# A two-layer graph network on one core: three output chunks open in the first batch, and the first dense step inside the last batch's last chunk

## The chip, the cores and the metric

One core of one Trainium2 chip. The metric is the device time of the whole program on that core in microseconds (us), as the median of the runs. PE is TensorE, ACT is ScalarE, DVE is VectorE, POOL is GpSimd and SP is SyncE, which here only issues transfers.

## The reference

B = 8 graphs of N = 2048 nodes with D = 256 features, H = 1024 hidden features, all in float32. `adj` is symmetric where it is zero but not in its values. LN is a layer norm without weights.

```python
# layer 0
d = (sum(adj, -1) + 1e-5) ** -0.5
s = einsum('bni,io->bno', x, weight)
x = LN(x + einsum('bnm,bmo->bno', d[:, :, None] * adj * d[:, None, :], s) + bias)
# layer 1
agg = epsilon * x + einsum('bnm,bmd->bnd', adj, x)
h = einsum('bnd,dh->bnh', agg, W1) + b1
h = silu(h * rsqrt(mean(h * h, -1) + 1e-6) * rms_weight)
x = LN(x + einsum('bnh,hd->bnd', h, W2) + b2)
```

## The kernel before

The kernel has two halves, each a program block with a barrier between them: `aggregate` (from L143) and `dense` (from L1060). Within each, every engine has one function that writes its whole instruction stream by hand in nested loops; semaphores order the engines against each other. So what an engine does next is fixed by the code, and a wait of one instruction holds up all that stand behind it on that engine.

**Precision.** Every float32 operand of a large product is split into a high half (a cast by ACT) and a low half (what is left, a subtraction by DVE or POOL). A product is then three matmuls or less: high by high, high by low, low by high.

**`aggregate`.** For each batch `b` there are eight chunks `c`. Chunks 0 to 3 are layer 0's aggregation for 512 output nodes each, 4 to 7 are layer 1's. A chunk has eight units `u`; a unit takes two of the 16 source tiles of 128 nodes. Its name is (c,u). For a unit, ACT casts 128x1024 of the transposed adjacency `at` to `unit_hi` (L570), DVE (L796) or, by a table, POOL (L701) subtracts to `unit_lo`, and PE does eight matmuls with `unit_hi` (L1043) and four with `unit_lo` (L1053), all of 512 columns, into two banks. There are three `unit_hi` buffers, so the casts run up to three units ahead of PE. `at` is made by DVE from row tiles of `adj` (L771). While a batch runs, the tiles of the next are loaded, summed and transposed between its units, each into the place of one that is no longer needed.

Layer 0 needs the degrees. ACT sums each row tile (L527); for each group of four tiles PE folds the sums (`fold_group`, L997), DVE reads them (`find_group`, L806), POOL raises them to the power of -0.5 (`invert_group`, L723), and ACT and DVE scale and split the features (`split_x`, L554 and L783, tile `feat`). After a chunk `j` of layer 0, ACT and DVE split its result `agg` (`split_agg`, L586 and L827), PE multiplies it with `w0` (`times_w(j)`, L1012 and L1018), DVE adds the residual and takes statistics (`add_up`, L893 to L899), POOL finds the factor of the norm, DVE normalises (L907) and ACT and DVE split the new features (`split_x1`, L561 and L789). The degrees of the next batch are summed within the running one: its tiles 0 to 7 when they come in as row tiles, and its tiles 8 to 15, the *node tiles*, from a load of their own, one after another, into `sum_rows` (`load_nodes`, SP, L434; `sum_nodes`, ACT, L544). A table sets at which units they stand, another one in the first batch. The load of the first node tile waits for the transpose of the running batch's last tile, each further load for the sum before it, and the next batch's row tiles in `sum_rows` for the last of these sums.

**The first batch** starts with nothing in place, so its order is a list of its own, `FIRST_ORDER`. A *slot* is a place in this list, from 0. The first 16 slots change between units of chunks 0 and 1, as row tiles come in; `transpose_tiles`, `sum_tiles`, `find_group` and `split_group` stand between the slots by hand.

**`dense`.** 32 steps (m,o), one for 512 nodes, here numbered 0 to 31. Of a step, ACT and DVE split the input (`split_agg`, L1207 and L1321), PE makes eight blocks of 128 hidden features with six matmuls each with w1 (L1435 to L1437), in turn into two banks, and ACT evicts each with its bias (L1246). The squares are made by DVE for the first two steps (L1316), by ACT later (L1235), and added by POOL (L1269); PE sums them over partitions (`sum_squares`, L1407) after block 1 of the next step, spreads the factor (`spread_rms`, L1417) after block 5, DVE scales (L1304), ACT takes Silu (L1214) and casts to `s_hi` (L1218), DVE subtracts to `s_lo` (L1329), and PE multiplies with w2 (L1453, L1455) two steps after the step's own w1 products. POOL adds the bias b2 to the residual (L1292), DVE adds it to the product (L1344) and norms (L1386). SP loads the inputs: `x_in` from `x_scratch`, `agg_raw` from `agg_scratch`, where ACT's queue stored them at the end of each layer 1 chunk. w1 and w2 are loaded and split in chunk 7 of the last batch (L668, L669, L962, L965).

## Time and profile before

| | before |
|---|---|
| median of 3 runs | 2383.58 us (2382.89 to 2384.05) |
| the profiled execution: its time, its span | 2381.47 us, 2379.7 us |
| mean granted clock of TensorE | 0.988 of full speed |
| PE busy | 2279.6 us (96%), 11094 matmuls |
| DVE busy | 1910.2 us (80%), 2903 instructions |
| ACT busy | 1610.4 us (68%), 2621 |
| POOL busy | 1097.5 us (46%), 814 |
| moved by DMA | 315.19 MB, mean 132 GB/s |

Times in rows count from the start of the span. The span leaves out 1.8 us of the execution's time (2381.47 less 2379.7); the profiled execution was 2.1 us below the median. Busy time alone says how much an engine had to do, not when it held up the others.

### The profile page before, as it was taken

What the parts mean: (1) busy time and instruction counts of PE and PEld (TensorE: products, weight loads), DVE (VectorE), ACT (ScalarE), POOL (GpSimd) and SP (SyncE); (2) the same over time, 40 slices, a digit from 0 to 9 for tenths busy, and PEclk for the clock granted to TensorE, in tenths of its full rate; (3) what the DMA queues carried; (4) which work ended last, traced back from release to release, by engine and by line L of the source; (5) the groups of instructions that cost most, each with busy time, mean ns of one, the idle gap of its engine ahead of it and who ended that gap; (6) DMA issues with size and microseconds to landing.
All of it is one profiled execution on the core that took longest, in us unless ns stands there. A gap on an engine that the chain in (4) does not pass through costs nothing. (4 is left out here: it accounts for less than half of the span.)

```text
span 2379.7 us, 32400 instructions
## 1 busy us (share of the span) xinstructions
PE 2279.6 (96%) x11094; PEld 1920.7 (81%) x11094; DVE 1910.2 (80%) x2903; ACT 1610.4 (68%) x2621; POOL 1097.5 (46%) x814
## 2 busy tenths in 40 slices
PE   2799999999999999999999999978999999999997
PEld 1678888888888888888888888867888888888886
DVE  4677878778877778777787787457999999999998
ACT  5567557657657746756756754538888888888884
POOL 1242432433333334334343244236676767676764
PEclk9899999999999999999999999989999999999999
DMA  9669859858867957966965951211121212222121
GB/s 201 144 161 217 186 142 215 198 136 198 209 142 190 231 128 182 230 141 160 234 163 144 238 130 36 86 50 45 54 80 54 75 60 66 68 59 75 54 63 54
DMA packets 170661, 315.19 MB, mean 132 GB/s; under 512 B 30464, under 2 KB 81152, under 8 KB 163328
## 3 DMA queue, kind: packets, MB, share of 16 engines
q1 hardware_dynamic: 165888, 296.34, 52.5%
q10 hardware_dynamic: 4608, 16.78, 1.9%
q8 instruction: 88, 1.44, 0.3%
q14 instruction: 77, 0.63, 0.1%
HBM read 262.68 MB, written 50.33 MB: 132 GB/s over the span
## 5 line engine op out<-in xcount | busy, mean ns | idle before, releaser
L1043 PE MATMUL bank<-unit_hi,feat 128*128 128x512 f32 x4096 | 1020.3, 391 | 21.5 <-ACT unit_hi L570 17.0
L1043 PEld LDWEIGHTS bank<-unit_hi,feat 128*128 128x128 f32 x4096 | 769.8, 189 | 181.7 <-ACT unit_hi L570 18.0
L570 ACT CAST unit_hi<-at 128x1024 fp32r<-128x1024 f32 x512 | 535.1, 1048 | 389.9 <-PE bank L1053 389.0
L796 DVE TENSOR_TENSOR unit_lo<-at,unit_hi 128x1024 fp32r<-128x1024 f32 x368 | 484.4, 1326 | 234.0 <-ACT unit_hi L570 232.5
L701 POOL TENSOR_TENSOR unit_lo<-at,unit_hi 128x1024 fp32r<-128x1024 f32 x144 | 356.3, 2474 | 674.2 <-ACT unit_hi L570 674.2
L1053 PE MATMUL bank<-unit_lo,feat 128*128 128x512 f32 x2048 | 550.1, 390 | 3.1 <-DVE unit_lo L796 2.6
L1053 PEld LDWEIGHTS bank<-unit_lo,feat 128*128 128x128 f32 x2048 | 385.8, 189 | 85.1 <-DVE unit_lo L796 3.3
L1453 PE MATMUL bank<-w2s,s_hi 128*128 128x512 f32 x960 | 340.0, 398 | 0.0
L1269 POOL TENSOR_TENSOR sum_sq<-sum_sq,sq 128x512 f32<-128x512 f32 x224 | 293.1, 1309 | 76.9 <-ACT sq L1235 36.3
L1455 PE MATMUL bank<-w2s,s_lo 128*128 128x256 f32 x960 | 269.5, 281 | 0.0
L1246 ACT ACTIVATE hid<-bank,b_sb 128x512 f32<-128x512 f32 x256 | 176.1, 688 | 96.7 <-PE bank L1437 95.8
L1435 PE MATMUL bank<-agg_in,w1s 128*128 128x512 f32 x512 | 209.3, 409 | 9.4 <-ACT hid L1246 5.1
L1453 PEld LDWEIGHTS bank<-w2s,s_hi 128*128 128x128 f32 x960 | 180.3, 188 | 44.6
L1214 ACT ACTIVATE hid<-hid,rms_sb 128x512 f32<-128x512 f32 x256 | 184.4, 720 | 39.9 <-DVE hid L1304 39.9
L1329 DVE TENSOR_TENSOR s_lo<-hid,s_hi 128x512 fp32r<-128x512 f32 x256 | 192.5, 762 | 21.7 <-ACT s_hi L1218 21.7
L1437 PE MATMUL bank<-agg_in,w1s 128*128 128x512 f32 x512 | 202.8, 396 | 0.0
L1436 PE MATMUL bank<-agg_in,w1s 128*128 128x512 f32 x512 | 201.7, 394 | 0.0
L1455 PEld LDWEIGHTS bank<-w2s,s_lo 128*128 128x128 f32 x960 | 181.3, 189 | 1.2
L1386 DVE TENSOR_SCALAR out<-out,mv,rstd 128x256 f32<-128x256 f32 x128 | 171.5, 1399 | 3.0 <-POOL rstd L1284 2.8
L1304 DVE TENSOR_TENSOR hid<-hid,bank 128x512 f32<-128x512 f32 x256 | 170.3, 675 | 1.5 <-PE bank L1417 1.5
L1218 ACT CAST s_hi<-hid 128x512 fp32r<-128x512 f32 x256 | 159.3, 622 | 8.2
L1292 POOL TENSOR_TENSOR x_in<-x_in,b_sb 128x256 f32<-128x256 f32 x128 | 149.8, 1199 | 0.0
(102 smaller groups left out, 2705.7 us busy)
## 6 DMA issues: line engine op xcount, KB each, us to landing
sum_rows<-adj SPq DMA_DIRECT2D x404, 256.0 KB, 5.0
x_rows<-adj SPq DMA_DIRECT2D x152, 256.0 KB, 7.2
third<-adj SPq DMA_DIRECT2D x148, 256.0 KB, 7.0
feat_x<-x SPq DMA_DIRECT2D x256, 64.0 KB, 4.6
third<-x SPq DMA_DIRECT2D x512, 32.0 KB, 3.5
x_scratch<-x SPq DMA_DIRECT2D x32, 512.0 KB, 6.4
agg_scratch<-agg_rows ACTq DMA_DIRECT2D x32, 512.0 KB, 7.1
agg_raw<-agg_scratch SPq DMA_DIRECT2D x32, 512.0 KB, 4.1
```

What stands on the lines that cost most here:

```text
L570: act.copy(ring_view(unit_hi, b, c, u), at_unit(b, c, u)).then_inc(hi_ready, 1)
L701: pool.tensor_tensor(ring_view(unit_lo, b, c, u), at_unit(b, c, u), ring_view(unit_hi, b, c, u).bitcast(F32), ALU.subtract).then_inc(pool_ ...
L796: dve.tensor_tensor(ring_view(unit_lo, b, c, u), at_unit(b, c, u), ring_view(unit_hi, b, c, u).bitcast(F32), ALU.subtract).then_inc(dve_lo, 1)
L1043: pe.matmul(outs[ob], feat[:, t, part_of, ob * P:(ob + 1) * P], hi[:, tt, :], start=(t == 0 and part_of == 0), stop=False)
L1053: last = pe.matmul(outs[ob], feat[:, t, 0, ob * P:(ob + 1) * P], lo[:, tt, :], start=False, stop=(t == NT - 1))
L1269: pool.tensor_tensor(sum_sq[:, o % 2, :], sum_sq[:, o % 2, :], sq[:, h, :], ALU.add)\
L1329: dve.tensor_tensor(s_lo[:, h, :], hid[:, o % 2, h, :], s_hi[:, h, :].bitcast(F32), ALU.subtract)\
L1435: pe.matmul(bank, w1s[:, 0, k, cols], a_hi[:, k, :], start=(k == 0), stop=False)
L1436: pe.matmul(bank, w1s[:, 0, k, cols], a_lo[:, k, :], start=False, stop=False)
L1437: last = pe.matmul(bank, w1s[:, 1, k, cols], a_hi[:, k, :], start=False, stop=(k == DK - 1))
L1453: pe.matmul(o_ps[t][:, :], s_hi[:, h, cols], w2s[:, h, :, :].rearrange("p s d -> p (s d)"), start=(h == 0), stop=False)
L1455: last = pe.matmul(o_ps[t][:, 0:D], s_lo[:, h, cols], w2s[:, h, 0, :], start=False, stop=(h == HK - 1))
```

## The change

Two things change, in one kernel.

**Start of the first batch.** The first 18 slots take units from three chunks and not two: chunk 2 stands in two banks of its own (4 and 5), and the products with w0 of chunks 0 to 2 use halves of banks 6 and 7. The last tile group (tiles 12 to 15, fourth fold) comes at a later slot, tiles 14 and 15 are transposed for the later chunks within chunk 2, the node tiles are loaded and summed later, and the three chunks' splits, products with w0, sums and norms have tables of their own.

**Start of `dense`.** The two halves become one program block. Each engine's part of `dense` is now a generator; the last batch calls `next(rest)` at fixed units to issue a piece of it. w1 is loaded to another place and split in chunk 5 of the last batch. Step 0's w1 products stand on PE after unit (7,0), its `sum_squares` after (7,2), its `spread_rms` after (7,3). ACT evicts step 0 after the cast of (7,3), and its Silu work stands after the casts of (7,6) and (7,7). w2 is loaded later and split in step 1. Step 1's sum of squares and spread stand behind blocks 3 and 7 of step 2; all later ones stay behind blocks 1 and 5. The low half of a dense input is now made in the place of the raw input, so SP's load of an input waits for the w1 products of an earlier step, for every step.

```diff
+        w1s = nc.alloc_sbuf_tensor_at("w1s", [P, 2, DK, H], F32R, offset=x1_offset)
+        w1_raw = nc.alloc_sbuf_tensor_at("w1_raw", [P, DK, H], F32, offset=sum_offset)
+        third_offset = nc.sbuf_base
+        third = keep("third", [P, QUADS, CH])
+        agg_in = [nc.alloc_sbuf_tensor_at("agg_in0", [P, 2, DK, CH], F32R, offset=third_offset),
+                  in_at("agg_in1", [P, 2, DK, CH], 4, F32R)]
+        agg_raw = [nc.alloc_sbuf_tensor_at("agg_raw0", [P, 2, DK, CH], F32, offset=third_offset)[:, 1, :, :],
+                   in_at("agg_raw1", [P, 2, DK, CH], 4)[:, 1, :, :]]
...
-FIRST_NODE_LOAD_AT = {**NODE_LOAD_AT, (1, 7): [], (2, 1): [9], (2, 3): [], (2, 4): [10], (2, 6): [], (2, 7): [11]}
-FIRST_NODE_SUM_AT = {**NODE_SUM_AT, (1, 7): [], (2, 1): [8], (2, 3): [], (2, 4): [9], (2, 6): [], (2, 7): [10]}
...
+               (2, 0), (2, 1), (2, 2), (2, 3), (2, 4), (2, 5), (0, 6), (0, 7), (1, 6), (1, 7), (2, 6), (2, 7))
+FIRST_NODE_LOAD_AT = {(2, 3): [8], (2, 6): [9], (3, 1): [10], (3, 4): [11], (3, 6): [12], (4, 1): [13], (4, 4): [14],
+                      (4, 6): [15]}
+FIRST_NODE_SUM_AT = {(2, 6): [8], (3, 1): [9], (3, 4): [10], (3, 6): [11], (4, 1): [12], (4, 4): [13], (4, 6): [14],
+                     (5, 1): [15]}
+FIRST_LATE_T_AT = {(2, 3): [15], (2, 5): [14]}
...
+FIRST_SCALE_AT = {(2, 7): [0, 1], (3, 0): [2, 3], (3, 2): [4, 5], (3, 3): [6, 7], (3, 5): [8, 9], (3, 6): [10, 11]}
+FIRST_NORM_AT = {(3, 1): [0], (3, 4): [1], (3, 7): [2]}
...
+FIRST_AGG_AT = {(2, 6): 0, (3, 0): 1, (3, 2): 2}
+FIRST_W_AT = {(2, 6): 0, (3, 1): 1, (3, 4): 2}
...
+FIRST_DONE = (20, 22, 24)
...
+        def agg_ps(b, c):
+
+            return agg_banks[2 if (b, c) == (0, 2) else c % 2]
+
+        def y_tile(b, j, i):
+
+            return psum[6 + i // 2][:, i % 2 * D:(i % 2 + 1) * D] if b == 0 and j < 3 else y_ps[i][:, 0:D]
...
+                sp.dma_start(w1_raw[:, :, :], g["w1"].rearrange("(k p) h -> p k h", p=P)).then_inc(w_in[0], 16)
...
+                sp.wait_ge(summed, B * NT + 1)
+                sp.dma_start(agg_raw[0], agg_scratch[0].rearrange("p (k n) -> p k n", k=DK)).then_inc(agg_here[0], 16)
+                wait_lo(sp, last_batch, LU + (NJ - 1) * UPC + 3)
+                sp.dma_start(agg_raw[1], agg_scratch[1].rearrange("p (k n) -> p k n", k=DK)).then_inc(agg_here[1], 16)
+                wait_lo(sp, last_batch, LU + (NJ - 1) * UPC + 7)
+                sp.dma_start(w2_raw[:, :, 1, :], g["w2"].rearrange("(h p) d -> p h d", p=P)).then_inc(w_in[1], 16)
...
             sum_tiles(12)
-            slots(10)
+            slots(10, 11)
             sum_tiles(14)
-            slots(11)
+            slots(12, 13)
             sum_tiles(15)
+            slots(14, 15)
             split_group(3)
+            slots(16, 17)
...
+                        elif (c, u) == (CPB - 3, 2):
+                            act.wait_ge(w_in[0], 16)
+                            act.wait_ge(feat_lo, B * 2 * NT)
+                            for stored in x1_stored:
+                                act.wait_ge(stored, B * (NJ // 2) * 16)
+                            act.copy(w1s[:, 0, :, :], w1_raw[:, :, :]).then_inc(w_hi, 1)
+                        elif (c, u) == (CPB - 3, 5):
+                            next(rest)
+                        elif c == CPB - 1 and u in (3, 5, 6, 7):
+                            if u == 6:
+                                wait_lo(act, b, LU + (NJ - 1) * UPC + 5)
+                            next(rest)
...
             transpose_tiles(12)
-            slots(10)
+            slots(10, 11)
             transpose_tiles(13)
-            slots(11)
+            slots(12, 13, 14)
             find_group(3)
+            slots(15)
             split_group(3)
+            slots(16, 17)
 
...
+                        elif (c, u) == (CPB - 3, 4):
                             dve.wait_ge(w_hi, 1)
-                            dve.tensor_tensor(w1s[:, 1, :, :], w1_in, w1s[:, 0, :, :].bitcast(F32), ALU.subtract)\
-                                .then_inc(w_ready, 1)
-                            dve.wait_ge(w_hi, 2)
-                            dve.tensor_tensor(w2s[:, :, 1, :], w2_in, w2s[:, :, 0, :].bitcast(F32), ALU.subtract)\
-                                .then_inc(w_ready, 1)
+                            dve.tensor_tensor(w1s[:, 1, :, :], w1_raw[:, :, :], w1s[:, 0, :, :].bitcast(F32),
+                                              ALU.subtract).then_inc(w_ready, 1)
+                        elif (c, u) == (CPB - 3, 7):
...
-                        if b == 0 and (c, u) in ((0, 0), (0, 2), (1, 0), (1, 4)):
-                            fold_group(((0, 0), (0, 2), (1, 0), (1, 4)).index((c, u)))
-                        if u == (7 if b == 0 and c == 1 else 1 if c == NJ else 2) and 1 <= c <= NJ:
-                            times_w(c - 1)
+                        if b == 0 and (c, u) in ((0, 0), (0, 2), (1, 0), (1, 7)):
+                            fold_group(((0, 0), (0, 2), (1, 0), (1, 7)).index((c, u)))
+                        if w_at(b, c, u) is not None:
+                            times_w(w_at(b, c, u))
...
+                        if is_last and c == CPB - 1 and u in (0, 2, 3):
+                            if u == 0:
+                                pe.wait_ge(agg_lo, b * CPB + c + 2)
+                                pe.wait_ge(summed, B * NT + 1)
+                            next(rest)
+                if is_last:
+                    for _ in rest:
+                        pass
...
+            sp.wait_ge(agg_stored[o % 2], (used(m, o) + 2) * 16)
+            sp.wait_ge(h_done, (NJ * m + o - 1) * HK)
+            sp.dma_start(agg_raw[o % 2], src.rearrange("p (k n) -> p k n", k=DK)).then_inc(agg_here[o % 2], 16)
...
+                    if i == 1 and h % 2:
+                        if h == 1:
+                            act.wait_ge(w_in[1], 16)
+                        act.copy(w2s[:, h - 1:h + 1, 0, :], w2_raw[:, h - 1:h + 1, 1, :]).then_inc(w_hi, 1)
...
+                square(m, o, range(2, 4))
+                split_w2(1)
+                square(m, o, range(4, 6))
+                split_w2(2)
+                square(m, o, range(6, 8))
+                split_w2(3)
+            if there(m, o, 1) and i > 1:
...
+                    if i > 1 and h == (3 if i == 2 else 1):
+                        sum_squares(m, o - 1)
+                    if i > 1 and h == (7 if i == 2 else 5):
+                        spread_rms(m, o - 1)
...
+        split_agg(0, 0)
+        yield
+        step(0, 0)
+        yield
+        split_agg(0, 1)
+        yield
+        for h in range(2):
+            activate(0, 0, h)
+        yield
+        for h in range(2, HK):
+            activate(0, 0, h)
+        yield
+        over_steps(act, step)
...
+        split_agg(0, 0)
+        yield
...
+        square(0, 0, range(HK))
+        yield
+        find_mean(0, 0)
+        yield
+        split_agg(0, 1)
+        yield
+        for h in range(4):
+            scale(0, 0, h)
+        yield
+        for h in range(4, HK):
+            scale(0, 0, h)
+            split(0, 0, h - 4)
+        for h in range(HK - 4, HK):
+            split(0, 0, h)
+        yield
+        over_steps(dve, step)
...
+        step(0, 0)
+        yield
...
+        pe.wait_ge(ones_set, 3)
+        sum_squares(0, 0)
+        yield
+        spread_rms(0, 0)
+        yield
```

Three places in the order of the instructions follow; names are those of tiles, and `x4` means four in a row.

DVE's order before, about the last tile group of the first batch: L796 makes low halves of units, L771 transposes, L777 reduces tile 13's sums, L806 is `find_group`, L783 splits features.

```order
L796 TENSOR_TENSOR unit_lo<-at,unit_hi 128x1024
L771 STREAM_TRANSPOSE at<-third 128x4x16x32
L796 TENSOR_TENSOR unit_lo<-at,unit_hi 128x1024
L777 TENSOR_REDUCE part<-agg_rows 128x4
L771 STREAM_TRANSPOSE at<-agg_rows 128x4x16x32
L806 TENSOR_SCALAR deg<-bank 32x4 x4
L783 SCALAR_TENSOR_TENSOR feat<-feat_x,dinv,feat 128x256 x4
L796 TENSOR_TENSOR unit_lo<-at,unit_hi 128x1024 x2
L771 STREAM_TRANSPOSE at<-sum_rows 128x4x16x32
```

The same place of the change (L854 is the subtraction for a unit, L829 the transpose, L835 the reduction, L864 `find_group`, L841 the features):

```order
L854 TENSOR_TENSOR unit_lo<-at,unit_hi 128x1024
L835 TENSOR_REDUCE part<-agg_rows 128x4
L829 STREAM_TRANSPOSE at<-agg_rows 128x4x16x32
L854 TENSOR_TENSOR unit_lo<-at,unit_hi 128x1024 x3
L864 TENSOR_SCALAR deg<-bank 32x4 x4
L854 TENSOR_TENSOR unit_lo<-at,unit_hi 128x1024
L841 SCALAR_TENSOR_TENSOR feat<-feat_x,dinv,feat 128x256 x4
L854 TENSOR_TENSOR unit_lo<-at,unit_hi 128x1024 x3
L829 STREAM_TRANSPOSE at<-sum_rows 128x4x16x32
L854 TENSOR_TENSOR unit_lo<-at,unit_hi 128x1024 x2
L829 STREAM_TRANSPOSE at<-x_rows 128x4x16x32
```

Three units now stand ahead of `find_group` and one ahead of the features, where none did.

ACT's order before, from the last batch's last chunk into `dense`: L570 casts for units, L588 and L593 take the chunk before out and store it, L1207 and L1246 belong to the dense half.

```order
L588 COPY agg_rows<-bank 128x512 x2
L570 CAST unit_hi<-at 128x1024
L668 CAST w1s<-x 128x2048
L669 CAST w2s<-sum_rows 128x8x256
L593 DMA agg_scratch<-agg_rows 128x1024
L570 CAST unit_hi<-at 128x1024 x5
L588 COPY agg_rows<-bank 128x512 x2
L593 DMA agg_scratch<-agg_rows 128x1024
L160 UNCONDITIONAL_BRANCH
L1201 UNCONDITIONAL_BRANCH
L1207 CAST agg_in<-agg_raw 128x1024
```

The same place of the change (L609 casts for units, L1317 evicts step 0, L1280 casts step 1's input, L1287 is Silu and L1291 its cast):

```order
L632 DMA agg_scratch<-agg_rows 128x1024
L609 CAST unit_hi<-at 128x1024
L1317 ACTIVATE hid<-bank,b_sb 128x512 x8
L609 CAST unit_hi<-at 128x1024 x2
L1280 CAST agg_in_55<-agg_raw_57 128x1024
L609 CAST unit_hi<-at 128x1024
L1287 ACT_TABLE_LOAD
L1287 ACTIVATE hid<-hid,rms_sb 128x512
L1291 CAST s_hi<-hid 128x512
L1287 ACTIVATE hid<-hid,rms_sb 128x512
L1291 CAST s_hi<-hid 128x512
L609 CAST unit_hi<-at 128x1024
```

The splits of w1 and w2 have left this chunk, and step 0's evictions and the first Silu blocks have come in between the casts.

DVE's order before, in step 1 of `dense`, with L1316 squares, L1321 the low half of the next input and L1367 the mean of step 1:

```order
L1316 TENSOR_TENSOR sum_sq<-hid 128x512
L1316 TENSOR_TENSOR sq<-hid 128x512
L1321 TENSOR_TENSOR agg_in<-agg_raw,agg_in 128x1024
L1316 TENSOR_TENSOR sq<-hid 128x512 x6
L1367 TENSOR_SCALAR mean_sq<-bank 128x4
```

The same place of the change (L1406 squares, L1429 quarters of w2, L1411 the next input, L1423 the mean):

```order
L1417 TENSOR_TENSOR s_lo<-hid,s_hi 128x512 x5
L1406 TENSOR_TENSOR sum_sq<-hid 128x512
L1406 TENSOR_TENSOR sq<-hid 128x512
L1429 TENSOR_TENSOR w2s<-w_raw,w2s 128x2x256
L1411 TENSOR_TENSOR agg_in_54<-agg_raw_56,agg_in_54 128x1024
L1406 TENSOR_TENSOR sq<-hid 128x512 x2
L1429 TENSOR_TENSOR w2s<-w_raw,w2s 128x2x256
L1406 TENSOR_TENSOR sq<-hid 128x512 x2
L1429 TENSOR_TENSOR w2s<-w_raw,w2s 128x2x256
L1406 TENSOR_TENSOR sq<-hid 128x512 x2
L1429 TENSOR_TENSOR w2s<-w_raw,w2s 128x2x256
L1423 TENSOR_SCALAR mean_sq<-bank 128x4
```

The low halves of step 0 stand ahead of the squares now, and four quarters of w2 between them.

## Rows read from the trace of the kernel before

**Rows 1.** The page's 40 equal slices: busy tenths of PE.

```profile
PE   2799999999999999999999999978999999999997
```

**Rows 2.** Timeline of PE, first batch: start us, us, what [idle before <-releaser].

```profile
82.16 3.48 PE L1043 MATMUL bank<-unit_hi,feat 128*128 128x512 f32 x8 [4.52 <-ACT unit_hi L570]
...
99.94 3.78 PE L1043 MATMUL bank<-unit_hi,feat 128*128 128x512 f32 x8 [4.52 <-DVE feat L783]
...
110.44 2.11 PE L1043 MATMUL bank<-unit_hi,feat 128*128 128x512 f32 x8 [2.11 <-ACT unit_hi L570]
...
118.84 1.98 PE L1043 MATMUL bank<-unit_hi,feat 128*128 128x512 f32 x8
...
121.56 1.98 PE L1043 MATMUL bank<-unit_hi,feat 128*128 128x512 f32 x8
...
127.83 2.12 PE L1012 MATMUL bank<-w0s,agg 128*128 128x256 f32 x16 [3.39 <-DVE x L893]
...
171.84 1.98 PE L1043 MATMUL bank<-unit_hi,feat 128*128 128x512 f32 x8
```

**Rows 3.** Timelines of DVE and ACT, first batch.

```profile
112.95 2.31 DVE L771 STREAM_TRANSPOSE at<-x_rows 128x2048 f32<-128x2048 f32 x1
...
121.95 1.92 ACT L544 ACTIVATE sum_rows<-sum_rows 128x2048 f32<-128x2048 f32 x1 [7.41 <-DMA sum_rows<-adj]
...
131.05 4.74 DVE L907 TENSOR_SCALAR x<-x,mean_var,rstd 128x256 f32<-128x256 f32 x4 [0.91 <-POOL rstd L717]
```

**Rows 4.** Groups of DVE, 103 to 172 us: count | busy, mean ns | idle before.

```profile
L796 DVE TENSOR_TENSOR unit_lo<-at,unit_hi 128x1024 fp32r<-128x1024 f32 x16 | 19.0, 1204 | 0.0
...
L893 DVE SCALAR_TENSOR_TENSOR x<-bank,dinv,third 128x256 f32<-128x256 f32 x12 | 5.7, 475 | 3.4 <-issue 3.4
...
L896 DVE BATCH_NORM_STATS2 stats<-x 128x6 f32<-128x256 f32 x12 | 5.1, 428 | 0.4
```

**Rows 5.** Timeline of PE where the halves meet.

```profile
1539.95 1.98 PE L1043 MATMUL bank<-unit_hi,feat 128*128 128x512 f32 x8
...
1569.07 0.47 PE L1435 MATMUL bank<-agg_in,w1s 128*128 128x512 f32 x1 [4.31 <-DVE agg_in L1321]
...
1589.86 1.86 PE L1407 MATMUL bank<-ones,sum_sq 128*128 128x1 f32 x8 [5.30 <-POOL sum_sq L1269]
...
1591.58 0.77 PE L1435 MATMUL bank<-agg_in,w1s 128*128 128x512 f32 x1
...
1610.90 1.86 PE L1407 MATMUL bank<-ones,sum_sq 128*128 128x1 f32 x8 [4.58 <-POOL sum_sq L1269]
...
1617.87 0.80 PE L1435 MATMUL bank<-agg_in,w1s 128*128 128x512 f32 x1 [5.10 <-ACT hid L1246]
...
1628.63 0.39 PE L1453 MATMUL bank<-w2s,s_hi 128*128 128x512 f32 x1
...
1642.71 0.95 PE L1407 MATMUL bank<-ones,sum_sq 128*128 128x1 f32 x8
```

**Rows 6.** Timelines of DVE and POOL in dense step 1.

```profile
1579.24 8.04 DVE L1316 TENSOR_TENSOR sq<-hid 128x512 f32<-128x512 f32 x6
...
1580.00 9.80 POOL L1269 TENSOR_TENSOR sum_sq<-sum_sq,sq 128x512 f32<-128x512 f32 x6 [3.43 <-DVE sq L1316]
```

**Rows 7.** Timelines of POOL and DVE, two dense steps in the middle.

```profile
1899.48 4.79 POOL L1292 TENSOR_TENSOR x_in<-x_in,b_sb 128x256 f32<-128x256 f32 x4
...
1923.59 4.79 POOL L1292 TENSOR_TENSOR x_in<-x_in,b_sb 128x256 f32<-128x256 f32 x4
...
1931.94 0.42 DVE L1344 TENSOR_TENSOR out<-bank,x_in 128x256 f32<-128x256 f32 x1
```

**Rows 8.** DMA issues, 1800 to 2300 us: count, KB each, us to landing.

```profile
x_in<-x_scratch SPq DMA_DIRECT2D x21, 512.0 KB, 4.9
```

**Rows 9.** Costliest groups of the whole span: count | busy, mean ns | idle before.

```profile
L1269 POOL TENSOR_TENSOR sum_sq<-sum_sq,sq 128x512 f32<-128x512 f32 x224 | 293.1, 1309 | 76.9 <-ACT sq L1235 36.3
...
L1214 ACT ACTIVATE hid<-hid,rms_sb 128x512 f32<-128x512 f32 x256 | 184.4, 720 | 39.9 <-DVE hid L1304 39.9
```

897 lines of the change are left out of this document (456 added, 441 removed).

## The prediction

> **What bounds the kernel now.** I read the page's slices first, for the engine that never rests. PE stands at 9 tenths or more from the third slice to the end, with two dips: the first slices, and one near two thirds of the span [rows 1]. So the time is PE's work plus what PE loses in these two places, and I read PE's timeline there.
>
> First place: the first batch. A unit (12 matmuls of 512 columns) takes 2.72 us at the full clock: start to start, 118.84 to 121.56 [rows 2]. From slot 8 (82.16) to the start of slot 32 (171.84) pass 89.7 us. In them lie 24 units (65.3), three products with w0 (24 matmuls of 256 columns, half of 512 each, 2.8 each, 8.4) and a fold (0.3), together 74.0. Lost: 15.7 us. The row at 82.16 shows why part of it is not idle time: eight matmuls took 3.48 us against 1.98, as after every idle time above 4.3 us in these rows, at the lower of the two clock levels. The idle times are 4.52, 2.11 and 3.39 us [rows 2]; the rest is low clock.
>
> Second place: the seam between the two halves. From the start of the last chunk (1539.95) to the first product with w2 (1628.63) pass 88.7 us. In them lie 8 units (21.8), three times 48 matmuls of 512 columns for steps 0 to 2 (10.9 each, 32.6) and four groups of small matmuls, 0.95 each by the row at 1642.71 (3.8): 58.2. Lost: 30.5 us. Idle before the marked rows: 4.31 (step 0 waits for the halves' barrier and the split of its input), 5.30 and 4.58 (sums of squares), 5.10 (evictions behind Silu work) [rows 5]. The low clock after them is read from the same rows: 1569.07 to 1584.56 holds 60 matmuls, 13.6 us of work in 15.5 (1.9 lost); 1589.86 to 1606.32 holds 48 and two small groups, 12.8 in 16.5 (3.7 lost); 1617.87 to 1628.63 holds 36 and one group, 9.1 in 10.8 (1.7 lost).
>
> **Part 1: three chunks open in batch 0.** Nothing is removed; PE's units change places. Between the second last fold and the last tile group PE had 4 units to do (slots 8 to 11), now 7 (to slot 14), and the last fold stands behind them. I walk the slots.
> - Slots 8 to 14 end at 82.16 + 4.2 + 6 x 2.72 = 102.7. Their operands are there: the three more units use only row tiles and features that slots 8 and 9 need too.
> - The fold and what follows it (degrees, power, features) was hidden by nothing before: 4.52 us. Now slots 15 to 17 lie over it. But ScalarE scales the features before it casts slot 16, so I expect 0.2 us at slot 15 and 1.7 at slot 16.
> - Slots 18 to 22 find all ready. DVE transposes tiles 15 and 14 between them; the last ends near 120.4, before at 115.3 [rows 3]. This is where the gain starts to be given back: the load of node tile 8 waits for it. In the rows the sum began at 121.95, 6.7 us after the transpose, and takes 1.9 to 2.1. ScalarE has this sum queued ahead of the cast of slot 23: it begins near 127.1, ends 129.1, the cast 130.1, and PE loses 0.7.
> - Slots 24 to 31 now carry the work on three chunks: three splits of agg, twelve sums with statistics (0.48 + 0.43 and some 0.2 for the rest, 1.1), three normalisations and eight feature splits, beside the units' own 1.20 [rows 4]. Before, this was spread over slots 15 to 33. Slot 24 has a split (two operations of half a unit's size, 1.3) and two sums (2.2) ahead of its low half on DVE, with two units to cover them once slot 23 is late: 1.4 us. Slot 27 has a split, four sums, one diagonal add and two feature splits ahead and its own 1.2, in all 1.3 + 4.4 + 0.8 + 0.7 + 1.2 = 8.4 us from the end of the second product with w0; PE has slots 25 and 26 and two thirds of 27 ahead of it, 7.3 us, but starts slot 26's low half late (2.4 us on GpSimd): I expect DVE at 150.8, PE at 147.3, so 3.5 us. Slots 30 and 31: 1.0 and 0.6.
> - The node tiles are a chain of their own: sum, semaphore, load, sum, 8.8 us each, eight of them. Started at 120.4 it ends near 195.5 with ScalarE's delays; PE reaches (5,2) at 196.7 instead of 201.9, and waits 0.7 there and 0.7 one unit later. Cover behind that is enough: the casts run three units ahead.
> Sum: 1.5 (slot 8, unchanged) + 0.2 + 1.7 + 0.7 + 1.4 + 3.5 + 1.0 + 0.6 + 1.4 = 12.0 lost against 15.7: **3.7 us gained**. Bounds: with no wait at slot 27 and none in chunk 5 it is 8.6. If every sum of slots 24 to 31 met a GpSimd operation as the normalisation at 131.05 did (4.74 us for four [rows 3]), two more of these at about 3 us each and a wait over 4.3 us with its low clock (2.4) make it a loss of 5.
>
> **Part 2: step 0 inside the last chunk.** w1 and the first agg tile are split in chunk 5 of the last batch, where ScalarE and DVE have no later batch to serve; price nothing, and if that cover were gone, 2 x 3 us. PE then does (7,0), step 0 (10.9), (7,1), (7,2), the sum of squares, (7,3), the spread, (7,4) to (7,7), step 1.
> - PE ends step 0 at 1553.6 and (7,2) at 1559.0. Step 0's evictions keep pace, since ScalarE has nothing else until (7,4). DVE starts the squares when GpSimd has split (7,3), at about 1546.2; GpSimd's seven adds at 9.80 / 6 = 1.63 each [rows 6] end near 1559.2. Wait: 0.3. The block barrier, the split of step 0's input, the wait for it (4.31) and the first sum's wait (5.30) are gone.
> - Silu of step 0: two blocks before the cast of (7,7), six after it. A block (0.72 and its cast) takes about 1.28 [rows 9], so they end near 1576.3, then ScalarE copies the last agg (1.1). PE ends (7,7) near 1574.6. Two banks let it do two blocks of step 1, then it waits: 1.0.
> - Step 1 ends near 1586.2. Its squares stand on DVE behind the split of step 2's input (ends near 1584.3), which waits on ScalarE: six squares and two quarters of w2 remain. At the row's 8.04 / 6 = 1.34 each under GpSimd's adds [rows 6] that is 10.7, plus one add (1.3): 1596.3. PE is at the sum (moved behind block 3 of step 2) at 1591.7. Wait: 4.6, and the low clock after it, 2.4 as the mean of the three above.
> Sum: 0.3 + 1.0 + 4.6 + 2.4 = 8.3 lost against 30.5: **22.2 us gained**. Bounds: without any contention the adds end at about 1593, the wait is 1.3 and the clock stays: 2.6 lost, 27.9 gained. If the evictions of step 1 wait as at 1617.87 too (5.10 and 1.7), 15.4 gained.
>
> In the second wait the trace shows DVE and GpSimd in each other's way: a 128x512 operation of DVE with two SBUF inputs should take half of a unit's 1.20, so 0.6 [rows 4], but took 1.34, and GpSimd's add 1.63 against its mean of 1.31 [rows 6, 9]. The Trainium skill, "SBUF — State Buffer", section "SBUF: two separate sides", says the pair of ports that the two share is locked for a whole instruction, the other engine standing still. By that rule alone a square and an add cost their sum, 1.9; six of them and two quarters of w2 would be 12.6 instead of 10.7, the wait 6.5, and this part 20.3. I keep the row, since it is the same six squares and adds.
>
> **Part 3: every later step.** The low half of agg is now made in place, so SP waits for the end of a step's w1 products before it loads the next input, and the load of x1 is queued behind that wait. A step takes 24.1 us (1899.48 to 1923.59 [rows 7]), so in the rows before the w1 products of the step that begins its w2 products at 1628.63 + 13 x 24.1 end at 1942.0 [rows 5, 7]. From now on x1 would be issued then, at 1942.4 behind the input's own issue; at 4.9 us to landing [rows 8] it lands at 1947.3. GpSimd begins to add the bias 24.1 us after 1923.59, at 1947.7. Cover: 0.4 us on GpSimd, and 3.5 more until DVE reads the sum (1931.94 + 24.1 = 1956.0 against 1947.7 + 4.8). Price: nothing.
>
> **Sum.** The profiled execution took 2381.47; less 3.7 and 22.2 it is 2355.6. The median of the runs is 2.1 above it, so **2357.7 us**.
>
> **The rivals.**
> - Part 1 gives nothing. For it: DVE's denser stretch and the node chain, which starts 5 us later. Against it: 4.52 + 2.11 + 3.39 of idle time do go. 2361.4.
> - The second sum does not hold PE (the adds at 1.3). 5.7 better: 2352. For it: DVE and GpSimd are free before. Against: the same six in the rows took 1.63.
> - Step 1's evictions stall too, 6.8 worse: 2364.5. For it: the same engine order held PE 5.10 before. Against: Silu is spread now.
> - Slower than before: in part 3 x1 lands late. From 8.8 us to landing on (0.4 + 3.5 + 4.9), each further us is paid in 29 steps: at 9.9 the whole gain of 26 is gone, at 11 it is 2390 and above. For it: the store of the output now follows the loads instead of leading them, and the cover on GpSimd shrinks to 0.4. Against: the queues carry the same transfers as before, and they landed in 4.9.
> - The change does not bring step 0 forward, since some wait of the last units puts it at their end: then only part 1 is left, 2380.
>
> **How the numbers follow.** Forecast 0.55 (own range 2354 to 2361), part 1 nothing or worse 0.17, second sum free 0.13, evictions 0.09, slower 0.04, no step 0 0.02. The range 2349 to 2367 takes in the bounds of both parts but for their far ends together. No change can be told within 0.2% (4.8 us): faster 0.94, same 0.02, slower 0.04.
>
> **What the new profile would show.** Right: PE without idle time from slot 8 to 14; small waits at slots 16, 23, 24, 27 (the last on DVE's low half); 48 w1 products between (7,0) and (7,1); no wait above 1.5 us until one before step 2's sum of squares; 24.1 us from step to step after it. The prediction fails if PE waits for DVE over 5 us in chunk 3, if the units of chunk 7 wait for ScalarE, or if step to step grows.

## The result: 0.7% faster, and less than forecast

The changed kernel takes 2366.97 us as the median of four runs (2364.57 to 2367.25); the kernel before takes 2383.3 beside it. The ratio is 0.9931, 95% interval 0.9919 to 0.9944: 16.3 us less, where 25.9 were forecast. The two profiled executions are 14.2 us apart (2381.47 and 2367.25); the sums below are made against these two. *Low clock* means below that TensorE was granted the lower of its two clock levels for part of a stretch (over 99.94 to 105.20 in the kernel before the mean granted clock is 0.50), and the us of it are what the stretch took beyond its work at the full clock and its idle time. *The chain* is the row of load, sum, next load of the node tiles; a *link* is the time from one sum's start to the next.

| | before | after |
|---|---|---|
| slot 8 starts | 82.16 | 82.43 |
| slot 8 to slot 32, unit (4,0) | 89.7 | 87.0 (forecast 84.6) |
| (4,0) to (6,0) | 46.35 | 51.7 (forecast 47.8) |
| (6,0) to the last batch's (7,0) | 1321.8 | 1321.8 |
| (7,0) to the first product with w2 | 88.7 | 71.3 (forecast 66.5) |
| from there to the end of the span | 751.1 | 751.3 |

So up to the last chunk the changed kernel is not 3.7 us faster but 3.0 slower, and the seam is 17.4 faster and not 22.2. The page's slices of the changed kernel, the answer to [rows 1]: the dip in the middle is gone.

```profile
PE   1899999999999999999999999999999999999997
...
PEclk8999999999999999999999999999999999999999
```

PE's timeline of the changed kernel in the first batch, the answer to [rows 2]. Slot 16 starts at 109.70, slot 17 at 113.80, slot 27's low half at 153.85, (4,0) at 169.47, the fourth product with w0 at 173.69; the last two rows with idle time are in chunk 5, and 221.15 is (6,0).

```profile
82.43 3.78 PE L1119 MATMUL bank<-unit_hi,feat 128*128 128x512 f32 x8 [4.52 <-ACT unit_hi L609]
...
109.70 2.59 PE L1119 MATMUL bank<-unit_hi,feat 128*128 128x512 f32 x8 [2.34 <-ACT unit_hi L609]
...
113.80 2.35 PE L1119 MATMUL bank<-unit_hi,feat 128*128 128x512 f32 x8
...
134.29 2.12 PE L1119 MATMUL bank<-unit_hi,feat 128*128 128x512 f32 x8 [0.80 <-ACT unit_hi L609]
...
153.85 1.19 PE L1129 MATMUL bank<-unit_lo,feat 128*128 128x512 f32 x4 [2.16 <-DVE unit_lo L854]
...
169.47 1.99 PE L1119 MATMUL bank<-unit_hi,feat 128*128 128x512 f32 x8
...
173.69 2.15 PE L1080 MATMUL bank<-w0s,agg 128*128 128x256 f32 x16 [1.32 <-ACT agg L625]
...
202.93 2.11 PE L1119 MATMUL bank<-unit_hi,feat 128*128 128x512 f32 x8 [0.36 <-ACT unit_hi L609]
...
212.86 2.11 PE L1119 MATMUL bank<-unit_hi,feat 128*128 128x512 f32 x8 [0.77 <-ACT unit_hi L609]
...
221.15 1.98 PE L1119 MATMUL bank<-unit_hi,feat 128*128 128x512 f32 x8
```

DVE's and ACT's rows of the same stretch: the features of the last group, which stand ahead of slot 16's cast, the transpose of tile 14, and the first and the last sum of a node tile.

```profile
107.01 1.71 ACT L593 ACTIVATE feat<-feat_x,dinv 128x256 fp32r<-128x256 f32 x4 [7.35 <-POOL dinv L773]
...
131.30 1.92 ACT L583 ACTIVATE sum_rows<-sum_rows 128x2048 f32<-128x2048 f32 x1 [6.74 <-DMA sum_rows<-adj]
...
198.96 1.92 ACT L583 ACTIVATE sum_rows<-sum_rows 128x2048 f32<-128x2048 f32 x1 [3.71 <-DMA sum_rows<-adj]
...
122.41 2.30 DVE L829 STREAM_TRANSPOSE at<-x_rows 128x2048 f32<-128x2048 f32 x1
```

The seam of the changed kernel, the answer to [rows 5]: (7,0), the sum of step 0, unit (7,3) behind it, step 1's third block, the sum of step 1, the first product with w2.

```profile
1542.91 1.98 PE L1119 MATMUL bank<-unit_hi,feat 128*128 128x512 f32 x8
...
1563.34 1.02 PE L1526 MATMUL bank<-ones,sum_sq 128*128 128x1 f32 x8 [1.18 <-POOL sum_sq L1354]
1564.22 2.94 PE L1119 MATMUL bank<-unit_hi,feat 128*128 128x512 f32 x8
...
1585.20 0.50 PE L1554 MATMUL bank<-agg_in,w1s 128*128 128x512 f32 x1 [1.89 <-ACT hid L1317]
...
1605.31 1.14 PE L1526 MATMUL bank<-ones,sum_sq 128*128 128x1 f32 x8 [4.21 <-POOL sum_sq L1354]
...
1614.18 0.48 PE L1573 MATMUL bank<-w2s,s_hi 128*128 128x512 f32 x1
```

What ended those waits, on POOL, ACT and DVE: step 0's seven adds, step 1's last six in three pairs, the table load ahead of the first Silu, the split of step 2's input after 4.95 us of idle time, and a quarter of w2.

```profile
1550.89 12.31 POOL L1354 TENSOR_TENSOR sum_sq<-sum_sq,sq 128x512 f32<-128x512 f32 x7 [1.24 <-DVE sq L1406]
...
1593.93 3.38 POOL L1354 TENSOR_TENSOR sum_sq<-sum_sq,sq 128x512 f32<-128x512 f32 x2 [5.72 <-DVE sq L1406]
1597.95 3.36 POOL L1354 TENSOR_TENSOR sum_sq<-sum_sq,sq 128x512 f32<-128x512 f32 x2 [0.63 <-DVE sq L1406]
1601.94 3.32 POOL L1354 TENSOR_TENSOR sum_sq<-sum_sq,sq 128x512 f32<-128x512 f32 x2 [0.63 <-DVE sq L1406]
...
1570.52 1.28 ACT L1287 ACT_TABLE_LOAD   x1 [0.63 <-DVE hid L1394]
...
1592.03 1.23 DVE L1411 TENSOR_TENSOR agg_in<-agg_raw,agg_in 128x1024 fp32r<-128x1024 f32 x1 [4.95 <-ACT agg_in L1280]
...
1594.37 1.79 DVE L1429 TENSOR_TENSOR w2s<-w_raw,w2s 128x512 fp32r<-128x512 f32 x1
```

The lost time of the seam is 71.3 less 58.2 of work, 13.1 us: 7.3 idle and 5.8 of low clock. Unit (7,3) took 4.42 and not 2.72, at a mean granted clock of 0.61 of full speed; sixty w1 products from 1585.20 took 15.9 and not 13.6, at 0.89; the rest lies behind the second sum, where the clock was 0.81 from 1605.3 to 1614.18.

The steady steps, the answer to [rows 7, 8]:

```profile
1909.32 4.79 POOL L1379 TENSOR_TENSOR x_in<-x_in,b_sb 128x256 f32<-128x256 f32 x4
...
1933.44 4.79 POOL L1379 TENSOR_TENSOR x_in<-x_in,b_sb 128x256 f32<-128x256 f32 x4
```

A step takes 24.12 us, as before, and these rows have no idle time ahead of them. POOL did wait for x1 in four steps, by 1.36 us at most (at 1814.27) and 2.8 in all, where the kernel before never did; PE's step did not grow by it.

### The profile page after: what moved, and what is told of

Its sections match the earlier page's. It is cut to its first block, busy times and chain, and to the rows that moved or that the text cites. A ratio compares the mean times of both kernels' runs of the same rounds, so it can differ in the third digit from the quotient of the medians.

```text
span 2365.5 us, 32372 instructions
## 1 busy us (share of the span) xinstructions
PE 2278.8 (96%) x11094; PEld 1916.2 (81%) x11094; DVE 1904.0 (80%) x2906; ACT 1610.6 (68%) x2624; POOL 1095.9 (46%) x814
## 4 chain that ended last, share of the span: by engine, by line
PE 89%; DMA 3%; ACT 2%; DVE 2%; SPq 1%; POOL 1%; issue 1%; POOLq 0%; ACTq 0%; DVEq 0%
PE bank L1119 37%; PE bank L1129 18%; PE bank L1573 9%; PE bank L1554 5%; PE bank L1575 5%; PE bank L1556 5%; PE bank L1555 5%; PE bank L1080 2%; DMA sum_rows<-adj 2%; PE bank L1094 1%; PE bank L1536 1%; PE bank L1526 1%; SPq L435 1%; DMA x_rows<-adj 1%; POOL sum_sq L1354 1%
## 5 line engine op out<-in xcount | busy, mean ns | idle before, releaser
L609 ACT CAST unit_hi<-at 128x1024 fp32r<-128x1024 f32 x512 | 534.7, 1048 | 385.9 <-PE bank L1129 385.0
L854 DVE TENSOR_TENSOR unit_lo<-at,unit_hi 128x1024 fp32r<-128x1024 f32 x368 | 481.9, 1319 | 240.6 <-ACT unit_hi L609 238.8
L1129 PEld LDWEIGHTS bank<-unit_lo,feat 128*128 128x128 f32 x2048 | 385.7, 189 | 88.7 <-DVE unit_lo L854 5.5
L1317 ACT ACTIVATE hid<-bank,b_sb 128x512 f32<-128x512 f32 x256 | 176.1, 688 | 83.4 <-PE bank L1556 82.3
L1287 ACT ACTIVATE hid<-hid,rms_sb 128x512 f32<-128x512 f32 x256 | 184.5, 721 | 39.3 <-DVE hid L1394 39.3
L1291 ACT CAST s_hi<-hid 128x512 fp32r<-128x512 f32 x256 | 159.2, 622 | 9.0 <-PE bank L1575 1.0
```

The lines of the kernel that those rows point to most:

```text
L609: act.copy(ring_view(unit_hi, b, c, u), at_unit(b, c, u)).then_inc(hi_ready, 1)
L854: dve.tensor_tensor(ring_view(unit_lo, b, c, u), at_unit(b, c, u), ring_view(unit_hi, b, c, u).bitcast(F32), ALU.subtract).then_inc(dve_lo, 1)
L1129: last = pe.matmul(outs[ob], feat[:, t, 0, ob * P:(ob + 1) * P], lo[:, tt, :], start=False, stop=(t == NT - 1))
```

## The experiments

Each is the changed kernel with the edit shown, but for the first two. Times between places in the program are PE's, from the profile.

**1 and 2. Each part alone.** The first kernel is the one before with only the new start, the second is the changed one with the old start.

> Only the start of the first batch is changed (three chunks open); the two halves are those of before. Forecast, its part 1: 3.7 us faster, ratio 0.9984. Theory A, from the two traces (first unit of the last chunk at 1539.95 before and at 1542.91 after): the start loses 3.0 us, ratio 1.0012, and that unit starts at 1542.9 here too; the gain of 2.4 at slot 32 is given back by slot 48, since the node tiles' sums end at 200.9 and not at 193.7. Rival B: the 3.0 us come from something that the two parts do to each other (the one program block, other places in memory); then this kernel shows the forecast's gain and the last chunk starts near 1536.

> Only dense step 0 inside the last chunk and what goes with it; the first batch is that of before. Forecast, its part 2: 22.2 us faster, ratio 0.9907. Theory A: 17.4 us less between the first unit of the last chunk and the first product with w2, nothing elsewhere, so some 2364 against 2381.5 in a profiled execution, ratio 0.9927, and the last chunk starts at 1539.95. Rival B (the parts disturb each other): nearer to 22, and the waits before the first sum, in step 1 and before the second sum differ from 1.18, 1.89 and 4.21.

The new start alone: 2385.1 us against 2382.65, ratio 1.001 (1.0001 to 1.0019), (6,0) at 220.93 where [rows 2]'s kernel has it at 218.19. The new seam alone: 2363.87 us, ratio 0.992 (0.9908 to 0.9932), with idle times of 1.17, 1.85 and 4.19. By the medians they are 2.5 us slower and 18.8 faster, together 16.3, which is what the change measures. The parts do not disturb each other; part 1 is a small loss, with an interval only just above 1, and part 2 carries the change.

**3. Tile 14 earlier.**

```diff
-FIRST_LATE_T_AT = {(2, 3): [15], (2, 5): [14]}
+FIRST_LATE_T_AT = {(2, 3): [15, 14]}
```

> The change, with row tile 14 transposed straight behind tile 15 in unit (2,3), where DVE was idle from 115.4 to 118.2. Theory A (the chain of the node tiles costs the time after slot 32): the transpose ends near 117.7 and not at 124.7, the first node sum comes near 125, the later ones are then held by their place in ScalarE's order and the last ends near 196; the waits at the fourth product with w0 (1.3), at (4,7) and in chunk 5 go: 3.5 to 5.3 us less than the change. Rival B (ScalarE's own work in chunk 5, the sums of the next batch's tiles at 3.1 us each, holds the casts): the waits of chunk 5 stay, under 1 us less. Rival C: DVE's transpose of 2.3 us so early delays the low halves of slots 18 to 20 and costs PE what it gains.

2360.54 us, ratio 0.9909 (0.9894 to 0.9924): 6.4 us less than the change by the medians, but not where I had put it, and not all from the edit. The profiled execution is 6.7 us shorter. 1.1 of it lies ahead of slot 8 and 2.5 in the seam, and the edit touches neither: the seam's idle time is the same 7.2 us, only its low clock is less (the last section has more on this). From slot 8 to (6,0) it took 135.7 us and not 138.7. Slots 8 to 32 took 83.8 us and not 87.0, since the first node sum no longer held back slot 23's cast (the waits of 0.80 and 0.85 ahead of slot 23 and in slot 24 are gone, 2.3 with what followed them). That much is the edit's. Slots 16 and 17 were 1.6 shorter after the same wait of 2.34, at the full clock, and slots 8 and 9 longer by 0.6. (4,0) to (6,0) took 51.9, as before the edit; rival B had said that these waits would stay, though runs 9 and 11 show another cause for them. The chain of the node tiles began 7.4 us earlier and its last sum came 4.2 earlier; PE's place had moved up by as much, so it met the chain as before.

```profile
123.89 1.92 ACT L583 ACTIVATE sum_rows<-sum_rows 128x2048 f32<-128x2048 f32 x1 [1.50 <-DMA sum_rows<-adj]
...
194.76 1.92 ACT L583 ACTIVATE sum_rows<-sum_rows 128x2048 f32<-128x2048 f32 x1 [4.00 <-DMA sum_rows<-adj]
```

**4. Slot 16 ahead of the features**, on ACT and DVE alike.

```diff
-            slots(14, 15)
+            slots(14, 15, 16)
             split_group(3)
-            slots(16, 17)
+            slots(17)
```

> The change, with the cast and the low half of slot 16 ahead of the last group's features on ScalarE and DVE. Theory A: the wait of 2.34 at slot 16 is ScalarE standing idle 7.35 us for the powers before a cast that needs none; it goes, and with it the low clock of slots 16 and 17 (1.8): slot 18 starts near 112.4 and not at 116.9, 4 us less there. Rival B: GpSimd's and DVE's chain of the fold (fold at 103.85, powers by 107.0, low features by 109.2) is late by itself, and slot 18, the first that needs the features, waits in slot 16's place: under 1 us less. What of it arrives at the last chunk is another question: if the chain of the node tiles sets the time after slot 32, it arrives as 0 to 1 us.

2361.47 us, ratio 0.9911 (0.9898 to 0.9925). Theory A: slot 16 started 3.2 us after slot 15 and not 5.7, slot 18 at 111.14 without a wait, and slots 8 to 32 took 82.7 us. From slot 8 to (6,0) that is 3.9 us less (134.8), of the 5.5 that the medians show. It arrived at the end, against what I thought possible: the transpose of tile 14 and with it the chain moved up too (first node sum 125.85, last 193.84). (4,0) to (6,0) stayed at 52.1.

**5. SP's load of node tile 11 ahead of loads of x**, with the edit of run 3.

```diff
-FIRST_NODE_LOAD_AT = {(2, 3): [8], (2, 6): [9], (3, 1): [10], (3, 4): [11], (3, 6): [12], (4, 1): [13], (4, 4): [14],
+FIRST_NODE_LOAD_AT = {(2, 3): [8], (2, 6): [9], (3, 1): [10], (3, 3): [11], (3, 6): [12], (4, 1): [13], (4, 4): [14],
```

> The kernel with the early transpose of tile 14, and in it SP's load of node tile 11 ahead of the loads of x of unit (3,3) and not behind them (with the early transpose alone it was issued 4.2 us after the sum it waits for, and the chain's lead of 7.4 us at its start was 4.2 at its end, while PE had moved up by as much). Theory A (chunks 4 and 5 of the first batch wait for the chain of node tiles): the last node sum ends near 192.6 and not at 196.7, unit (4,0) to (6,0) takes 47.0 to 49 us and not 51.9 (46.35 before), 3 to 5 us less in all. Rival B (what ScalarE has to do beside the casts in chunk 5): (4,0) to (6,0) stays at 51 or more, though the chain ends earlier.

2361.8 us, ratio 0.9912 (0.9898 to 0.9927); a miss. The load of tile 11 came 3.5 us earlier, the next one stood behind loads of x and a store until 158.93, and the last sum started at 194.82, where it was. PE was at (4,0) 1.7 us later than in run 3, counted from slot 8, and yet at (6,0) at the same time, 217.08 and 216.99. That is the mark of something that holds it, and it led me to measure distances over all kernels: from the start of a node sum on ACT to the start of a unit on PE. What lies between them is ACT's own order. In the changed kernel ACT stood idle for tile 12's load, summed it and went on without a pause to the split of `agg`, and it is this split for which the fourth product with w0 waits at 173.69:

```profile
170.67 1.92 ACT L583 ACTIVATE sum_rows<-sum_rows 128x2048 f32<-128x2048 f32 x1 [3.22 <-DMA sum_rows<-adj]
...
172.58 1.05 ACT L625 CAST agg<-bank 128x512 fp32r<-128x512 f32 x2
```

| kernel | sum of tile 12 | (4,1) after | sum of tile 15 | (5,3) after |
|---|---|---|---|---|
| before | 160.01 | 17.37 | 191.75 | 12.84 |
| changed | 170.67 | 5.95 | 198.96 | 7.49 |
| 1, start alone | 170.04 | 5.95 | 198.30 | 7.47 |
| 3, tile 14 early | 166.72 | 5.95 | 194.76 | 7.48 |
| 4, slot 16 first | 165.86 | 5.95 | 193.84 | 7.48 |
| 5, load 11 early | 166.56 | 5.96 | 194.82 | 7.47 |
| 9, below | 163.01 | 7.14 | 191.71 | 7.47 |
| 10, below | 159.81 | 8.11 | 189.53 | 7.47 |
| 11, below | 159.49 | 9.10 | 186.98 | 8.82 |

**6. Step 0's sum and spread one unit later.**

```diff
-                        if is_last and c == CPB - 1 and u in (0, 2, 3):
+                        if is_last and c == CPB - 1 and u in (0, 3, 4):
```

> The change, with PE's sum of squares of step 0 behind unit (7,3) and its spread behind (7,4), one unit later each. The sum's wait of 1.18 and the low clock of unit (7,3) behind it (1.7) go. Theory A (each wait stands for itself, as my sum had it): 2.9 us less. Theory B (ScalarE's row from the spread over the table load, eight Silu blocks and the last copy to the first eviction of step 1 sets when step 1 goes on): the spread ends at 1569.7 as before, the eviction comes at 1584.5 as before, the wait in step 1 grows from 1.89 to 4.8, and 0 to 1 us is left.

2367.19 us, ratio 0.9934 (0.9919 to 0.9949): nothing gained, theory B. The sum had no wait, and the wait in step 1 was 3.98 where it had been 1.89. It ended at the same time to 0.1 us:

```profile
1564.93 0.95 PE L1526 MATMUL bank<-ones,sum_sq 128*128 128x1 f32 x8
...
1585.10 0.80 PE L1554 MATMUL bank<-agg_in,w1s 128*128 128x512 f32 x1 [3.98 <-ACT hid L1317]
```

**7. The quarters of w2 behind the squares.**

```diff
-                square(m, o, range(2, 4))
-                split_w2(1)
...
+                square(m, o, range(2, 8))
+                for p in range(4):
+                    split_w2(p)
```

> The change, with all four quarters of w2's low half behind step 1's squares on DVE. Forecast's view (DVE's work ahead of the last square sets the second sum, the quarters at 1.75 each under GpSimd's adds): three quarters less, 4 to 5 us earlier, the wait of 4.21 and its low clock (1.7) go nearly all. Theory B (GpSimd's adds at 1.66 each, six of them in a row from 1593.9, since DVE stood idle for 4.95 us ahead of the split of step 2's input): the last add ends near 1603.9 and not at 1605.3, 1.3 us less.

2364.46 us, ratio 0.992 (0.9903 to 0.9936). The wait fell by 1.24 to 2.97, theory B: with nothing between them, six squares and six adds of POOL went in step, and the adds ended the wait. The 1.24 is what the quarters had cost: in the changed kernel POOL twice waited 0.63 for a square behind a quarter.

```profile
1590.24 8.08 DVE L1406 TENSOR_TENSOR sq<-hid 128x512 f32<-128x512 f32 x6
...
1583.63 1.27 POOL L1354 TENSOR_TENSOR sum_sq<-sum_sq,sq 128x512 f32<-128x512 f32 x1 [14.18 <-DVE sq L1406]
...
1591.01 10.11 POOL L1354 TENSOR_TENSOR sum_sq<-sum_sq,sq 128x512 f32<-128x512 f32 x6 [6.10 <-DVE sq L1406]
...
1601.17 1.87 PE L1521 MATMUL bank<-ones,sum_sq 128*128 128x1 f32 x8 [2.97 <-POOL sum_sq L1354]
```

**8. The seam mended.** The edits of 6 and 7, and besides:

```diff
+        act.activation(table_in[:, :], ln_eps4[:, 0:1], ACT.Silu)
...
-        for h in range(2, HK):
+        for h in range(2, HK - 2):
...
+                    if i == 1 and h < 2:
+                        activate(0, 0, HK - 2 + h)
...
+            if i == 1:
+                square(m, o, range(2, 4))
             if there(m, o, -1):
                 split_agg(*((m, o + 1) if o + 1 < NJ else (m + 1, 0)))
```

> The change, with the seam mended in one kernel: sum and spread of step 0 one unit later; the Silu table loaded by a one-column Silu while ScalarE is idle ahead of the spread; the last two Silu blocks behind the first two evictions of step 1; squares 2 and 3 of step 1 ahead of the split of step 2's input; the quarters of w2 behind the squares. If ScalarE's row sets step 1 (theory B of the run with the sum one unit later), the first eviction comes some 4 us earlier, near 1580.7, and the wait in step 1 is under 1; the last add of step 1 ends near 1598 to 1600 and the wait at the second sum is under 1.5: 6 to 10 us less than the change. If instead GpSimd's adds set the second sum whatever DVE does ahead of it, 3 to 5 us less.

2360.3 us, ratio 0.9905 (0.989 to 0.9919). From step 0 to the first product with w2 it took 62.45 us and not 68.55. Of these 6.1 us, 3.2 are idle time and 2.9 low clock. ACT's row does set step 1, as expected: its first eviction came at 1579.39, 4.1 us earlier counted from (7,0), and step 1 waited three times, 1.6 us in all, where under 1 was expected. Which of the table load and the two moved Silu blocks gave how much is not shown, as no run has one without the other. The second sum still waited 2.67 (under 1.5 expected), for adds that took 1.68 each:

```profile
1591.45 6.72 POOL L1359 TENSOR_TENSOR sum_sq<-sum_sq,sq 128x512 f32<-128x512 f32 x4 [0.63 <-DVE sq L1411]
...
1598.22 1.05 PE L1528 MATMUL bank<-ones,sum_sq 128*128 128x1 f32 x8 [2.67 <-POOL sum_sq L1359]
```

**9. The chain unblocked**, with the edit of run 3: loads of node tiles 11 to 14 and sums of 12 and 13 a unit earlier.

```diff
+FIRST_NODE_LOAD_AT = {(2, 3): [8], (2, 6): [9], (3, 1): [10], (3, 3): [11], (3, 5): [12], (4, 0): [13], (4, 3): [14],
+                      (4, 6): [15]}
+FIRST_NODE_SUM_AT = {(2, 6): [8], (3, 1): [9], (3, 4): [10], (3, 6): [11], (4, 0): [12], (4, 3): [13], (4, 6): [14],
+                     (5, 1): [15]}
```

> The early transpose of tile 14, and every link of the chain of node tiles put where its data comes: SP's loads of tiles 12, 13 and 14 one unit earlier (ahead of the loads of x, which wait for DVE's sums), ScalarE's sums of tiles 12 and 13 one unit earlier. In the five kernels with three chunks open so far PE starts unit (4,1) 5.95 us after the start of tile 12's sum, and unit (5,3) 7.5 us after the start of tile 15's, whatever lies ahead. Theory A (the chain holds PE): tile 12's sum starts near 163.5 and not at 166.6, tile 15's near 191.7 and not at 194.8; then PE is free of it, (4,0) to (6,0) takes 46.4 to 48 us (46.35 before, 51.7 in the change) and the sums of the start come to 3 us less than with the early transpose alone. Rival B (something else with the same distance, ScalarE's load): PE keeps its 50 us or more there though the sums start earlier.

2361.68 us, ratio 0.9904 (0.9889 to 0.9919). By the medians this is no better than run 3 (2360.54). The profiled execution, at 2357.36, is the lowest of the four, the others took 2361.67 to 2362.49; so what follows shows where PE was held, and not what the edit is worth in the whole. The chain let (4,1) go (distance 7.14), and (4,0) to (6,0) took 49.2 and not 51.9. It still held (5,3), 1.8 us behind its place. Theory A for the mechanism, half the remedy.

**10. All mended**: the edits of 4, 8 and 9, and step 1's sum behind block 5 of step 2.

```diff
-                    if i > 1 and h == (3 if i == 2 else 1):
+                    if i > 1 and h == (5 if i == 2 else 1):
```

> Everything together: the unblocked chain; slot 16 ahead of the last group's features; the mended seam, and step 1's sum of squares behind block 5 of step 2 and not behind block 3, since GpSimd's seven adds take 1.68 each whatever DVE does around them (they ended at 1598.2 in the mended seam, 2.7 us after PE had come). If the parts add up: first batch 6 to 9 us less than the change (slot 16: 4.2; chain: 5), seam 6.1 as measured and another 2.7 to 4.2, so 15 to 19 us less than the change in all, 2348 to 2352 us. If the chain or another wait takes back what slot 16 gives, 2352 to 2356.

2348.78 us, ratio 0.9854 (0.9838 to 0.9871): the parts add up; by the medians it is 18 us below the change. In the profiled executions slot 8 to (6,0) is 8.6 us less (6 to 9 expected) and the seam 9.2 less (8.8 to 10.3 expected). The second sum came at 1591.08 without a wait, though PE now waited 1.17 for an eviction in step 2, and (7,0) began at 1533.4.

**11 and 12. The chain further ahead, and, on top of it, epsilon's second diagonal later** (both with the edits of 10).

```diff
-FIRST_NODE_LOAD_AT = {(2, 3): [8], (2, 6): [9], (3, 1): [10], (3, 4): [11], (3, 6): [12], (4, 1): [13], (4, 4): [14],
-                      (4, 6): [15]}
+FIRST_NODE_LOAD_AT = {(2, 3): [8], (2, 6): [9], (3, 1): [10], (3, 2): [11], (3, 4): [12], (3, 6): [13], (4, 3): [14],
+                      (4, 5): [15]}
...
-FIRST_EPS_AT = {(2, 6): [0], (3, 3): [1], (5, 2): [2], (5, 5): [3]}
+FIRST_EPS_AT = {(2, 6): [0], (4, 3): [1], (5, 2): [2], (5, 5): [3]}
```

> All mended, and the chain of node tiles freed once more: SP's loads of tiles 11, 12, 13 and 15 and ScalarE's sums of 10, 11 and 14 one or two units earlier (in the run before, the load of tile 13 was issued at 164.3 though the sum it waits for ended at 161.7, behind loads of x; the last sum started at 189.5 and PE's unit (5,3) came 7.47 after it). Theory A: the last sum starts near 185.5, unit (5,3) is free of it (distance over 8), (4,0) to (6,0) takes 46.4 to 47.5 and not 49.4, 2 to 3 us less in all than with all mended. Rival B: some other link (a cast, a load of x that now stands behind a node load) is late in its place and PE loses it there: 0 to 1 us less, or more time.

> The same with epsilon's second diagonal (1.32 on DVE) added at (4,3) and not ahead of the low half of slot 27. Theory A: the wait at slot 27 falls by 1.3 and its low clock may stay away, 1.3 to 2.7 us less at slot 28; if the chain of node tiles is out of the way this arrives at the end. Rival B: the chain holds PE at unit (5,3) again and takes it back, 0 to 0.5 us.

2347.63 us, ratio 0.9853 (0.9836 to 0.9869), and 2348.12 us, ratio 0.9855 (0.9841 to 0.987). In the first the last sum started at 186.98, (5,3) came 8.82 after it, free, and (4,0) to (6,0) took 47.3. But slot 30 now waits 1.98: DVE stood idle at 151.37 for 2.43 us for the store of the first normalised tiles, which SP issues behind a node load. So both theories hold, each for its place: slots 8 to 32 took 82.4 and not 80.7, and slot 8 to (6,0) 129.7 where run 10 has 130.1. In run 12 the wait at slot 27 fell by 0.4 and not by 1.3, and nothing arrives (130.3).

```profile
151.37 0.48 DVE L953 SCALAR_TENSOR_TENSOR x<-bank,dinv,third 128x256 f32<-128x256 f32 x1 [2.43 <-DMA x_scratch<-x]
...
159.24 1.21 PE L1129 MATMUL bank<-unit_lo,feat 128*128 128x512 f32 x4 [1.98 <-DVE unit_lo L854]
```

## Why the prediction missed by 9 us, step by step

**The sign and the mechanism of part 2: right.** Step 0 stands on PE between (7,0) and (7,1), the barrier's wait and the 5.30 are gone, the steady steps did not change, x1 landed in time (part 3). The measured 2366.97 lies at the very end of the range (2349 to 2367), inside it by 0.03 us and so by luck, and outside the forecast's own 2354 to 2361. That the changed kernel would be faster came from part 2 alone.

**Part 1, slots 15 to 17: 1.9 forecast, 4.6 measured.** The wait was seen (1.7 for 2.34). Its low clock was not: I took from [rows 2] that it comes after idle times above 4.3, and slots 16 and 17 lost 1.8 after one of 2.34, at a mean granted clock of 0.76. Run 4 shows that wait and clock cost go when the cast needs not wait for the powers.

**Part 1, slots 22 to 31: 7.2 forecast, 6.1 measured.** Slot 27 waited 2.16 on DVE's low half (3.5 forecast). Slots 8 and 9 lost 2.4 and not 1.5.

**Part 1, the chain of the node tiles: the step that failed.** I let it start at 120.4, run at 8.8 a link, end near 195.5 with delays, and charged 1.4 us in chunk 5. Its last sum ended at 200.9, 5.4 later. The start gave most of this: 124.7 and not 120.4, since tile 14 is transposed only at 122.41, on DVE behind a low half that began at 120.90. The pace gave the rest: 9.7 a link (67.7 for seven), since SP's loads stood behind loads of x and ACT's sums behind casts. That pace could be had beforehand: in the kernel before, the same eight sums start at 121.95 to 191.75, 10.0 a link. There it cost nothing, since PE came to (4,1) 17.37 us after the start of tile 12's sum and not 5.95. The late chain cost up to 5.3: the fourth product with w0, which I had as free, 1.6, and (4,6) to (5,7) the rest. The table of distances and runs 9 and 11 show the chain as the cause of some 4.2 of this. Another 1.1, at (5,4) and (5,5), stands behind ACT's sum of a row tile of the next batch; it was still there, 0.8 and 1.5 us, when runs 11 and 12 had freed the rest, so its cause stays open. The rival that part 1 gives nothing, for the denser stretch and this chain, was the true one for the start; it came out 3 us on the losing side of it.

**Part 2, the first sum: 0.3 forecast, 1.18 measured, and 1.7 of low clock behind it.** The adds took 12.31 / 7 = 1.76 each, not the 1.63 of [rows 6]. Run 6 shows that taking this wait away by a later place is worth nothing: ACT's row of Silu ends at the same time.

**Part 2, step 1: 1.0 forecast, 1.89 measured, and 2.3 of low clock.** The table load (1.28) was not in my sum at all, and ACT's row began late by the first sum's wait and low clock (2.9). Run 8 moved the load and two Silu blocks.

**Part 2, the second sum: 4.6 forecast, 4.21 measured, for a partly wrong reason.** I let DVE's queue set it. DVE had stood idle 4.95 us ahead of the split of step 2's input, because ACT's cast of it stands behind an eviction, and then six adds of POOL had to follow, 11.3 us with their pauses. Run 7 shows how it divides: the quarters, on which I had put it, were worth the two pauses of 0.63, and the adds themselves the rest. The low clock of the whole seam was the larger miss: 2.4 forecast, 5.8 measured.

What the prediction said of the two ports holds in part. A square and an add in step took 1.68 (10.11 / 6), an add with DVE idle 1.27, a square alone 0.69. The Trainium skill, "SBUF — State Buffer", section "SBUF: two separate sides", has one engine stand still while the other's instruction holds the pair; by that alone it would be their sum, which I estimate from the two rows as 1.96. The trace shows contention, by these rows less than that. How much less is not shown: two squares in a row take 1.28 (at 1550.06 in the changed kernel) and not 1.38, so the times of single instructions overlap, and their sum is somewhat too high.

**The sum.** Forecast gain 25.9 on the profiled execution, measured 14.2: part 1 took 6.7 of the difference, part 2 4.8, the rest 0.2. Beside the medians it is 25.9 and 16.3. The two largest terms of it are the chain (up to 3.9) and the low clock (3.4 in the seam alone).

**Two slips that did not move the sum.** Of the 30.5 us lost in the old seam, my rows name 26.6. A fifth wait stood in unit (7,5), where DVE split w2 ahead of the unit's low half; the change takes it away with the rest:

```profile
1558.10 1.20 PE L1053 MATMUL bank<-unit_lo,feat 128*128 128x512 f32 x4 [2.58 <-DVE unit_lo L796]
```

And if x1 landed late in 29 steps, the gain of 26 would be gone at 9.7 us to landing and not at 9.9, and 11 us would cost 64, far above 2390.

## What to carry to other kernels

When an engine's waits are taken away, look for chains that run beside it at a pace of their own (load, sum, load into the same buffer): they were hidden by the slowness that goes. The old trace has their pace: read it there from the first link to the last, not from one link. Measure the distance from such a chain's events to the bound engine's over several kernels: where it is the same to 0.02 us whatever lies ahead (5.95 and 7.48 here), it is a strong sign that the chain holds it, even if the profile names the last engine of it, and the test is to move the chain and see the distance open (7.14, 8.82). A gain at one wait counts only if the next wait's releaser moves too.

## What the runs showed that was not expected

The low clock after a wait is not the same from kernel to kernel. The seam is the same code in the changed kernel and in runs 2, 3, 4, 5 and 9, with the same 7.2 to 7.3 us of idle time, and it took 71.3, 71.3, 68.8, 70.6, 70.3 and 68.7 us: 2.6 us apart by low clock alone. After the first sum's wait of 1.17 to 1.20, unit (7,3) took 4.4 us in the changed kernel and in runs 4 and 5, and 2.8 in runs 2, 3, 7 and 9; the mean granted clock over it was 0.61 in the changed kernel and 1.00 in run 2. And in the first batch slot 16 took 4.10 in the changed kernel and 2.90 in run 3, both after a wait of 2.34. The Trainium skill, "TensorE: Matmul & The Clock Gate", section "Part 1: The HAM clock gate (the "warmup" mystery)", calls the number of slow matmuls at the start of a kernel run-variable. The traces here show the like in the middle of a stream, between kernels with the same code and the same wait, with the numbers above; what decides it is not shown. So a gain of 2 or 3 us has to be read from the stretch that was edited, and not from the whole time. Runs of one kernel spread by up to 5 us here (2357.36 to 2362.49 in run 9).
